# Normed tokens transposed one place later in the kernel's last program

## The edit

TensorE's `turn_n` for the next block moves from the end of place 5, after the down product of the fourth routed expert (`sum_down(b, 4)`), to place 6, after the gate and up products of the sixth routed expert (`products(b, 6)`) and before the down product of the fifth (`sum_down(b, 5)`). ScalarE's copy of the transpose, `copy_n`, moves with it from place 5 to place 6, behind the silu of the sixth expert. VectorE's list is unchanged: `scale` stays at place 5, behind the products of the fifth expert's hidden values. The MLP's first gate and up products, which read the copy, stay at the end of place 6.

```diff
                     for x in range(NX + 1):
                         if x < NX and (b or x):
                             products(b, x)
+                        if x == 6 and c < NB:
+                            t.turn_n(pe, c, B)
                         if x:
                             sum_down(b, x - 1)
...
                         if x == 2:
                             t.project(pe, c, A)
-                        if x == 5:
-                            t.turn_n(pe, c, B)
                         if 6 <= x <= 8:
                             gate_up(c, x - 6)
...
                         if x == 4:
                             t.square2(nc.scalar, c)
-                        if x == 5:
+                        if x == 6:
                             t.copy_n(nc.scalar, c, B)
```

## The program it belongs to

```python
y = x + N(S) @ out_proj.T                 # mixer and residual
n = N(y)                                  # the "normed tokens"
y = y + (silu(n @ gate_w.T) * (n @ up_w.T)) @ down_w.T
x = LN(x + y)
c = routing weights of x (sigmoid scores, the best 8 of 16, scaled)
out = LN(x + shared(x) + sum over e of c[e] * expert[e](x))
# each expert: (silu(x @ w_gate.T) * (x @ w_up.T)) @ w_down.T
```

## The kernel as it stood

| What | Value |
|---|---|
| median of 3 runs | 1767.86 us (1767.39 to 1773.58) |
| profiled execution | 1773.7 us, its span 1771.9 us |
| granted TensorE clock, mean of the span | 0.971 of full speed |
| PE matmul busy | 1664.6 us, 94% |
| DVE busy | 1274.1 us, 72% |
| ACT busy | 1189.0 us, 67% |
| POOL busy | 191.5 us, 11% |
| transpose of the normed tokens in the last program, first and last start | 1556.7 and 1677.7 us |

### One profiled run, no edit

The page is one execution under the profiler, slowest core; times in us unless marked ns, Lnnn a source line. Parts: engine busy times, 40 slices in busy tenths (PEclk is TensorE's granted clock), DMA queues, the critical chain, the costliest instruction groups (busy, mean ns, idle before and its releaser), DMA issues. The chain is left out here.

```text
span 1771.9 us, 25873 instructions
## 1 busy us (share of the span) xinstructions
PE 1664.6 (94%) x9970; PEld 781.4 (44%) x9970; DVE 1274.1 (72%) x1836; ACT 1189.0 (67%) x2424; POOL 191.5 (11%) x165
## 2 busy tenths in 40 slices
PE   8999999999999999878999999999979699899998
PEld 4333333333333333244344444455556366544443
DVE  5888888888888888347888777666457576555555
ACT  5588888888888888855677777777635666333432
POOL 1000000000000000041000011011252100001100
PEclk8899999999999999989999999999989899999999
DMA  2000000000000000010000000000010000302220
GB/s 64 1 1 1 1 1 1 1 1 1 1 1 1 1 1 1 1 48 1 1 1 1 1 1 1 1 1 1 1 49 1 23 1 1 148 2 96 102 92 22
DMA packets 10202, 29.98 MB, mean 17 GB/s; under 512 B 792, under 2 KB 5536, under 8 KB 7904
## 3 DMA queue, kind: packets, MB, share of 16 engines
q1 hardware_dynamic: 10080, 28.33, 4.5%
HBM read 27.15 MB, written 1.18 MB: 16 GB/s over the span
## 5 line engine op out<-in xcount | busy, mean ns | idle before, releaser
L934 DVE TENSOR_REDUCE a_part_max<-a_ps 128x2 f32<-128x1024 f32 x512 | 602.8, 1220 | 96.6 <-PE a_ps L734 96.0
L919 ACT ACTIVATE a_probs<-a_ps 128x512 f32<-128x512 f32 x1024 | 533.1, 615 | 131.5 <-PE a_ps L829 129.1
L934 DVE TENSOR_REDUCE f_part_max<-f_ps 128x2 f32<-128x1024 f32 (+3 forms) x320 | 328.0, 1061 | 127.3 <-PE f_ps L734 67.5
L829 PE MATMUL a_ps<-a_q_shift,a_KA 64*128 64x512 f32 x1024 | 368.2, 448 | 4.0 <-POOL a_q_shift L713 2.4
L919 ACT ACTIVATE f_probs<-f_ps 128x512 f32<-128x512 f32 (+3 forms) x640 | 300.1, 539 | 100.4 <-PE f_ps L829 49.4
L829 PEld LDWEIGHTS a_ps<-a_q_shift,a_KA 64*128 64x128 f32 x1024 | 166.3, 187 | 290.5 <-ACT a_probs L919 274.9
L734 PE MATMUL a_ps<-a_KA,a_q_open 64*128 64x512 f32 x1024 | 276.8, 469 | 4.2 <-DVE a_part_max L934 3.2
L849 PE MATMUL a_psO<-a_probs,a_VA 128*32 128x512 f32 x2048 | 275.0, 609 | 3.9 <-ACT a_probs L919 3.9
L829 PE MATMUL f_ps<-f_q_shift,f_KA 64*128 64x512 f32 (+3 forms) x640 | 222.7, 433 | 5.3 <-POOL f_q_shift L713 2.2
L734 PE MATMUL f_ps<-f_KA,f_q_open 64*128 64x512 f32 (+3 forms) x640 | 168.1, 427 | 6.8 <-DVE f_part_max L934 6.1
L829 PEld LDWEIGHTS f_ps<-f_q_shift,f_KA 64*128 64x128 f32 x640 | 105.2, 187 | 149.3 <-ACT f_probs L919 137.8
(11 more groups left out here) (374 smaller groups left out, 1804.1 us busy)
## 6 DMA issues: line engine op xcount, KB each, us to landing
t_c_all<-c_rows SPq DMA_DIRECT2D x16, 1024.0 KB, 7.9
t_experts<-in_experts SPq DMA_DIRECT2D x1, 2304.0 KB, 8.4
W<-in_weights SPq DMA_DIRECT2D x1, 1574.0 KB, 6.4
X<-in_x SPq DMA_DIRECT2D x4, 256.0 KB, 3.8
out<-X SPq DMA_DIRECT2D x4, 256.0 KB, 6.8
first_experts_w<-in_experts SPq DMA_DIRECT2D x1, 768.0 KB, 4.6
K<-in_consts SPq DMA_DIRECT2D x1, 580.0 KB, 5.8
R<-in_rows SPq DMA_DIRECT2D x1, 530.0 KB, 6.3
```

The source lines that it names most:

```text
L829: mm = pe.matmul(bank(r)[:, lo:512], g.KA[rows, 2 * n + jp, P * s:P * s + P], q_shift[rows, u % 2, jp, lo:512], start=True, stop=not diag)
L919: nc.scalar.activation(probs[:, st % 2, j, lo:512], bank(r)[:, lo:512], ACT.Exp, scale=SCALE).then_inc(ring_read, 1)
L934: dve.tensor_reduce(part_max[:, 4 * q + 2 * jp:4 * q + 2 * jp + 2, c], ps1[:, k % 2, :, 0:b - a], AX_X, ALU.max).then_inc(max_read, 1)
```

## On the chip

Change in run time: -0.25%.

The changed kernel took 1766.52 us (median of 20 runs, 1762.95 to 1769.78), the kernel before 1770.55 us (20 runs, 1767.30 to 1782.53). The ratio is 0.9975, 95% interval 0.9965 to 0.9986: about 4.4 us faster, between 2.5 and 6.2 us.

The account below looks back on a forecast made before the run. The prediction took TensorE to set the pace where the change acts; gains of 1.6 + 1.6 + 1.25 = 4.45 us, of which 4.3 were kept, gave 1763.6 us, between 1760.8 and 1768.0.

Parts of the forecast that it names:

- TensorE sets the pace where the change acts: At the place of the change, TensorE's products follow one another at 0.86 us and bound the kernel.
- TensorE stops only once in a pass: In each of three passes TensorE stops once, before the normed tokens' transpose: 1.25 us in the first, 1.74 in the second.
- VectorE can't be earlier: Second pass: the normalizing stands behind the fifth expert's hidden values, which ended at 1616.37, and ends at 1616.97.
- 1.25, 1.6 and 1.6 us for the passes: Gains claimed on TensorE's path in the first, second and third passes, by filling the wait before the transpose.
- 4.23 forecast: Second pass: the MLP's gate product starts near 1618.5 instead of 1620.10, 1.6 us gained.
- the forecast allowed 0.09 us from the copy's end to the gate product: Second pass: ScalarE's copy ends at 1618.41 and the MLP's gate product starts near 1618.5.
- The forecast's sum of 4.45 us: The three passes' gains on TensorE's path, 1.6 + 1.6 + 1.25 us, of which 4.3 were kept.
- The forecast time of 1763.6 us: Whole changed kernel: 1763.6 us, between 1760.8 and 1768.0, with chance 0.97 for within 0.5%.
- The way that the prediction saw to a slower kernel: ScalarE's copy behind a late sixth-expert silu: gate product no earlier, 0.3 us more per pass, 1768.8 us; slower: chance 0.01.

## Afterwards

### Why the prediction was right

The main cause of the gain is TensorE's order alone: its stop before the transpose of the normed tokens, 1.25, 1.74 and 1.74 us in the three passes, is now filled, up to 0.18 us in the second pass, with two products that need nothing from VectorE. With only TensorE's transpose moved, and ScalarE's copy left in its old place, the stretch of TensorE from the start of the mixer's projection to the start of the MLP's down products took 26.33 us in the second pass, as with the full change (26.33) and against 27.79 us before; the ratios agree (0.9975, interval 0.9953 to 0.9997, against 0.9975, interval 0.9965 to 0.9986), though the former is too wide to show it alone. With only ScalarE's copy moved, the stop of 1.74 us stayed and the stretch took 27.80 us, so ScalarE's half of the change adds nothing.

That TensorE sets the pace where the change acts, and that the stop is pure loss, was right. With the transpose reading a tile that is long ready, in the old order, the same stretch took 25.84 us, and the whole kernel 0.9970 of its time (interval 0.9949 to 0.9991); no new wait showed. The gains of the passes add up to the end: TensorE of the changed kernel was 2.70 us ahead when the first pass reached the changed place (a difference of the two executions, not of the change), 3.98, 5.44 and 6.92 us ahead after the three passes, and 6.91 us at the last transpose. That TensorE stops only once in a pass was not exact: in the second and third passes there are also short waits for hidden values, 0.38 us at most, and in the first one of 1.75 us; none of them lies at the place of the change.

That VectorE can't be earlier was right: the transpose still starts 2.76 us after the down product of the fourth expert in the second pass, to the hundredth (1617.03 − 1614.27 before, 1613.05 − 1610.29 with the change).

The sizes were close. Forecast were 1.25, 1.6 and 1.6 us for the passes, the traces show 1.28, 1.46 and 1.48. The MLP's gate product came 4.29 us after that down product, as against 4.23 forecast (1618.5 − 1614.27) and 5.83 before; the forecast allowed 0.09 us from the copy's end to the gate product, and it took 0.14 (1614.44 to 1614.58). A further 0.07 us goes in the step from the gate product to the up product: it was 0.93 us (1615.51 − 1614.58) and not 0.86. The gate product's weights' load starts just ahead of it there (1614.55), and 0.43 us ahead in the kernel before (1619.67 and 1620.10); that this is why the step is longer isn't shown. The forecast's sum of 4.45 us was lowered to 4.3 without a reason given; that this came nearer to the 4.2 us in the traces and the 4.4 us by the ratio is luck. The forecast time of 1763.6 us is 2.9 us under the measured median of 1766.52 us, because it was counted from three runs with a median of 1767.86 us, and twenty runs of the same kernel have 1770.55 us.

The way that the prediction saw to a slower kernel, a copy so late behind the sixth expert's silu that nothing is won, didn't come about, because the silu moves with its product: in the changed kernel it ran 1612.20 to 1612.80, and the copy didn't start until 1613.75, when the transpose was done. That the copy must be covered is real, though: with the transpose one product later still, behind the fifth expert's down product and directly ahead of the MLP's gate product, TensorE waited 0.87 us for the copy in the second pass, and the kernel kept only about half of the gain, 2.1 us in the traces (ratio 0.9985, interval 0.9969 to 1.0001, which doesn't decide it).

What is left: the stretch took 26.33 us with the change and 25.84 us with no wait at all, so 0.49 us of the second pass's 1.95 us is still lost, 0.18 us in the wait still left ahead of the transpose, 0.06 us in the step behind the transpose, 0.17 us ahead of the gate product and 0.07 us in the step behind that.

### What to carry to other kernels

When an engine with an ordered list stops at one instruction for another engine, count the stop (start to start, less the usual step) and move that instruction behind just so much independent work as fills it; here 1.72 us of products filled 1.90 us. Count what stands behind it as well, up to its own reader: one product of 0.86 us about covered the copy of 0.69 us, and without it half of the gain was gone. A gain of only 0.25% is read more surely from one distance within the trace, between instructions that both kernels have, than from the difference of two spans.

### What the runs showed that was not expected

A VectorE product of two tiles in SBUF took longer while GpSimd added two tiles. In the changed kernel's second pass (timeline, all engines) the two came to lie on each other:

```profile
1613.24 1.26 POOL L2323 TENSOR_TENSOR Y<-Y,X 128x512 f32<-128x512 f32 x1
...
1613.79 1.26 DVE L2553 TENSOR_TENSOR t_hid<-t_prod,t_c_all 128x512 f32<-128x512 f32 x1
```

The product (L2553) takes 0.69 us elsewhere, and 1.26 us here and in the third pass; it ends 0.55 us after GpSimd's add does (1615.05 and 1614.50). With the transpose one product later still it ended 0.55 us after the add again (1613.89 and 1613.34). With the transpose reading a ready tile the product began later within the add and took 0.83 us, and again it ended 0.55 us after it (1611.58 and 1611.03). The product ahead of it (L2547), which has one input in PSUM, took its usual 0.69 us beside the same add, 1613.06 to 1613.75. The Trainium skill, page SBUF — State Buffer, section "Who interferes with whom", says that a VectorE instruction with two SBUF inputs contends with a GpSimd instruction that reads SBUF, that the ports they share are an exclusive lock, and that the order of issue decides who blocks. These numbers agree with it for the add. They don't for GpSimd's small powers on 128x4 elements, which read SBUF too: such a power ran from 1611.16 to 1612.17 in the changed kernel, and the product that began beside it at 1611.70 took its usual 0.69 us. The longer product cost nothing here, as TensorE takes up that hidden value 3.04 us after it is done (its reader starts at 1618.09).

The 1.89 us that the changed kernel's profiled execution lost ahead of the change in the first pass are mostly clock. The view of stretches (us from the span's start, then the length and the busy time and count of PE, PEld, DVE, ACT and POOL, the granted clock, the DMA share, GB/s) shows of that execution:

```profile
1536.50:1541.40 4.90, 2.90 (x7) 1.06 (x6) 1.76 (x4) 0.91 (x2) 0.00 (x0) 1.00 0.99 411
1541.40:1546.50 5.10, 5.10 (x21) 4.03 (x20) 1.45 (x5) 0.60 (x1) 0.00 (x0) 0.67 0.94 397
```

TensorE had been idle for 2.00 us, until 1540.46, for a hidden value that waits for a transfer, and between 1541.5 and 1542.0 the granted clock fell to half (0.50 from 1542.0 to 1545.0, the lower of its two levels, 1.2 GHz); TensorE was busy all through that stretch, and from 1545.5 the clock was at 1.00 again. In the kernel before the same idle time was 1.75 us, in the four experiments 1.19 to 1.54 us, and the clock stayed at 1.00 there in all five. The kernel with TensorE's part alone has TensorE's order of the changed kernel, and its first pass took 25.59 us as against 27.22 us. All this lies ahead of the first instruction that the change moves, so it belongs to one execution, not to the change: one in six profiled ones, and how often it happens in others was not measured.
